# One matmul in place of three for the summary row, with its one-hot table made in the first stage

### Which function is being tuned?

```python
def _L0_xattn_ref(Z, kv, decay, W_in, b_in, W_out, b_out, gamma, beta):
    K = sigmoid(decay)
    x = einsum('btd,ed->bte', kv, W_in) + b_in
    # scan over t: s = K * s + x[t]; states holds every s
    proj = einsum('btd,ed->bte', states, W_out) + b_out
    summary = mean(proj, axis=1, keepdims=True)      # (32, 1, 512)
    y = Z + summary                                  # Z: (32, 100, 512)
    mu = mean(y, axis=-1, keepdims=True)
    var = mean((y - mu) ** 2, axis=-1, keepdims=True)
    return (y - mu) / sqrt(var + LN_EPS) * gamma + beta

x = x + tanh(g_xattn[0]) * _L0_xattn_ref(_layernorm(x), ctx_2048, ...)
x = x + tanh(g_ffn[0]) * _L0_ffn_ref(_layernorm(x), ...)   # mixture of experts
```

### What does the change do?

The summary is computed three times over, on partitions 0 to 31, 32 to 63 and 64 to 95, by a matmul whose stationary operand holds three copies of the transposed rows. Each third keeps one of the three terms. The one-hot table has three copies on the same 96 partitions, and one matmul of 96 rows per tile adds the terms. GpSimd makes the table at the end of its work in the first stage.

```diff
-            g["summary"] = l0.enter_context(nc.sbuf_tensor("summary", [B, 3, D], BF16))
+            g["summary"] = l0.enter_context(nc.sbuf_tensor("summary", [3 * B, D], BF16))
+            g["own"] = l0.enter_context(nc.sbuf_tensor("own", [3 * B, TOK], BF16))
...
+                def mark_own():
+
+                    st.did(pool.memset(own[:, :], 1.0))
+                    st.settle()
+                    for n in range(3):
+                        rows = own[n * B:(n + 1) * B, :]
+                        st.did(pool.affine_select(out=rows, in_=rows, compare_op=ALU.is_ge, fill=0.0,
+                                                  base=0, pattern=[[1, TOK]], channel_multiplier=-S))
+                    st.settle()
+                    for n in range(3):
+                        rows = own[n * B:(n + 1) * B, :]
+                        st.did(pool.affine_select(out=rows, in_=rows, compare_op=ALU.is_ge, fill=0.0,
+                                                  base=S - 1, pattern=[[-1, TOK]], channel_multiplier=S))
+                    st.settle()
...
                 repeat(pool, Steps(pool, None), 16, part, unroll=2)
+                mark_own()
...
-                act.activation(sumT[1][:, :, :], bank[5][:, 0:DC * B].rearrange("p (c b) -> p c b", c=DC),
-                               ACT.Copy).then_inc(fin_act, 1)
+                for n in range(3):
+                    act.activation(sumT[1][:, :, n * B:(n + 1) * B],
+                                   bank[5][:, 0:DC * B].rearrange("p (c b) -> p c b", c=DC),
+                                   ACT.Copy).then_inc(fin_act, 1)
...
-                st.did(dve.tensor_copy(summary[:, 0, :], sumrow[:, 1, :]))
+                st.did(dve.tensor_copy(summary[:, :], sumrow[:, 1, :]))
                 st.settle()
-                st.did(dve.tensor_tensor(left[:, :], sumrow[:, 1, :], summary[:, 0, :], ALU.subtract))
+                st.did(dve.tensor_tensor(left[:, :], sumrow[:, 1, :], summary[:, :], ALU.subtract))
                 st.settle()
-                st.did(dve.tensor_copy(summary[:, 1, :], left[:, :]))
+                st.did(dve.tensor_copy(mid[:, :], left[:, :]))
                 st.settle()
-                st.did(dve.tensor_tensor(summary[:, 2, :], left[:, :], summary[:, 1, :], ALU.subtract))
+                st.did(dve.tensor_copy(summary[B:2 * B, :], mid[B:2 * B, :]))
+                st.did(dve.tensor_tensor(summary[2 * B:3 * B, :], left[2 * B:3 * B, :], mid[2 * B:3 * B, :],
+                                         ALU.subtract))
...
-                st.did(pool.memset(own[:, :], 1.0))
                 st.settle()
-
-                st.did(pool.affine_select(out=own[:, :], in_=own[:, :], compare_op=ALU.is_ge, fill=0.0,
-                                          base=0, pattern=[[1, TOK]], channel_multiplier=-S))
-                st.settle()
-                pool.affine_select(out=own[:, :], in_=own[:, :], compare_op=ALU.is_ge, fill=0.0,
-                                   base=S - 1, pattern=[[-1, TOK]], channel_multiplier=S).then_inc(made, 1)
...
-                pe.wait_ge(made, 1)
...
-                        for n in range(3):
-                            ins = pe.matmul(bank[4 + j % 3][:, :], own[:, bass.ds(t * (GT * P) + j * P, P)],
-                                            summary[:, n, :], start=n == 0, stop=n == 2)
-                        ins.then_inc(own_ps, 1)
+                        pe.matmul(bank[4 + j % 3][:, :], own[:, bass.ds(t * (GT * P) + j * P, P)],
+                                  summary[:, :], start=True, stop=True).then_inc(own_ps, 1)
```

More of the change, by code:

```diff
@@ L192, in summary_phase @@
         amax, inv = sb("amax", [P, 32]), sb("inv", [P, 32])
-        bias2 = sb("bias2", [B, 2, D])
+        bias2 = sb("bias2", [3 * B, 2, D])
         WT = [sb(f"WT{k}", [P, DC, D]) for k in range(2)]
-        sumrow = sb("sumrow", [B, 2, D])
-        sumT = [sb(f"sumT{n}", [P, DC, B]) for n in range(2)]
-        left = sb("left", [B, D])
+        sumrow = sb("sumrow", [3 * B, 2, D])
+        sumT = [sb("sumT0", [P, DC, B]), sb("sumT1", [P, DC, 3 * B])]
+        left = sb("left", [3 * B, D])
+        mid = sb("mid", [3 * B, D], BF16)
+        own = g["own"]
         gains_in, bias_in, sq_in = sem("gains_in"), sem("bias_in"), sem("sq_in")
@@ L220, in _ @@
                     sp.dma_start(bias2[:, n, :],
-                                 src.rearrange("(a n) -> a n", a=1).to_broadcast([B, D])).then_inc(bias_in, 16)
+                                 src.rearrange("(a n) -> a n", a=1).to_broadcast([3 * B, D])).then_inc(bias_in, 16)
                 def load(t, k):
@@ L355, in _ @@
                 dve.wait_ge(bias_in, 32)
-                st.did(dve.tensor_scalar(bias2[:, 0, :], bias2[:, 0, :], wsum[0:B, 3:4], None, ALU.mult))
+                st.did(dve.tensor_scalar(bias2[:, 0, :], bias2[:, 0, :], wsum[0:3 * B, 3:4], None, ALU.mult))
                 st.settle()
                 for n in range(2):
+                    rows = 3 * B if n else B
                     dve.wait_ge(fin_ps, 1 + 2 * n)
-                    dve.tensor_tensor(sumrow[:, n, :], bank[6 + n][0:B, :], bias2[:, n, :],
+                    dve.tensor_tensor(sumrow[0:rows, n, :], bank[6 + n][0:rows, :], bias2[0:rows, n, :],
                                       ALU.add).then_inc(fin_dve, 1)
                 dve.wait_ge(fin_dve, 2)
-                st.did(dve.tensor_copy(summary[:, 0, :], sumrow[:, 1, :]))
+                st.did(dve.tensor_copy(summary[:, :], sumrow[:, 1, :]))
                 st.settle()
-                st.did(dve.tensor_tensor(left[:, :], sumrow[:, 1, :], summary[:, 0, :], ALU.subtract))
+                st.did(dve.tensor_tensor(left[:, :], sumrow[:, 1, :], summary[:, :], ALU.subtract))
                 st.settle()
-                st.did(dve.tensor_copy(summary[:, 1, :], left[:, :]))
+                st.did(dve.tensor_copy(mid[:, :], left[:, :]))
                 st.settle()
-                st.did(dve.tensor_tensor(summary[:, 2, :], left[:, :], summary[:, 1, :], ALU.subtract))
+                st.did(dve.tensor_copy(summary[B:2 * B, :], mid[B:2 * B, :]))
+                st.did(dve.tensor_tensor(summary[2 * B:3 * B, :], left[2 * B:3 * B, :], mid[2 * B:3 * B, :],
+                                         ALU.subtract))
             @block.tensor
@@ L428, in _ @@
                         for c in range(DC):
-                            ins = pe.transpose(bank[5][:, c * B:(c + 1) * B], sumrow[:, 0, c * P:(c + 1) * P],
+                            ins = pe.transpose(bank[5][:, c * B:(c + 1) * B], sumrow[0:B, 0, c * P:(c + 1) * P],
                                                ident[0:B, 0:B])
@@ L432, in _ @@
                     if n:
-                        pe.wait_ge(fin_act, 1)
+                        pe.wait_ge(fin_act, 3)
                     else:
@@ L436, in _ @@
                     for c in range(DC):
-                        ins = pe.matmul(bank[6 + n][0:B, :], sumT[n][:, c, :], WT[n][:, c, :],
+                        ins = pe.matmul(bank[6 + n][0:3 * B if n else B, :], sumT[n][:, c, :], WT[n][:, c, :],
                                         start=c == 0, stop=c == DC - 1)
@@ L467, in route_phase @@
 def route_phase(nc, g, x_f, gamma, beta, gate_w, ws_gate, ws_up, ws_down, x1_d, xs_d, pick_d, slots_d):
-    ident, gains, bank, summary = g["ident"], g["gains"], g["bank"], g["summary"]
+    ident, gains, bank, summary, own = g["ident"], g["gains"], g["bank"], g["summary"], g["own"]
     SUBS = [(0, 3), (3, 2)]
@@ L491, in route_phase @@
         gamma_b, beta_b = sb("gamma_b", [P, D]), sb("beta_b", [P, D])
-        own = sb("own", [B, TOK], BF16)
         before, ones = sb("before", [P, P], BF16), sb("ones", [P, P], BF16)
@@ L640, in constants @@
                                        ).then_inc(made, 1)
-                    pool.wait_ge(made, 3)
+                    pool.wait_ge(made, 2)
                 def part(t, _):
@@ L827, in part @@
                     if not later(t, 1):
-                        dve.wait_ge(made, 3)
+                        dve.wait_ge(made, 2)
                     for m, tiles in enumerate(HALVES):
```

### What did one profiled run look like?

The page is one execution under the profiler, slowest core; times in us unless marked ns, Lnnn a source line. Parts: engine busy times, 40 slices in busy tenths (PEclk is TensorE's granted clock), DMA queues, the critical chain, the costliest instruction groups (busy, mean ns, idle before and its releaser), DMA issues. The chain is left out here.

```text
span 2350.6 us, 35529 instructions
## 1 busy us (share of the span) xinstructions
PE 2099.9 (89%) x12062; PEld 1197.9 (51%) x12163; DVE 1558.6 (66%) x2651; ACT 642.5 (27%) x1263; POOL 659.7 (28%) x523
## 2 busy tenths in 40 slices
PE   6862898999699975899999999699999999999998
PEld 1221545555477753566666666344444444444443
DVE  8957666763378863555555563487777777787775
ACT  1112122212266651444344444111111111111110
POOL 4544444242022222443333332011111111111110
PEclk9985899999899996999999999799999999999999
DMA  8746233121377753343333332000000000000000
GB/s 276 239 142 221 89 113 126 45 84 47 128 251 252 254 182 86 108 132 105 114 106 109 107 113 67 30 14 27 27 27 13 27 27 27 18 22 27 27 22 9
DMA packets 134028, 225.51 MB, mean 96 GB/s; under 512 B 20486, under 2 KB 45062, under 8 KB 133968
## 3 DMA queue, kind: packets, MB, share of 16 engines
q1 hardware_dynamic: 111280, 179.54, 23.8%
q10 hardware_dynamic: 12544, 23.66, 3.2%
q0 software_dynamic: 10144, 21.53, 3.0%
HBM read 166.68 MB, written 62.70 MB: 98 GB/s over the span
## 5 line engine op out<-in xcount | busy, mean ns | idle before, releaser
L2079 PE MATMUL bank<-upT,xqT 128*128 128x512 bf16 x1152 | 272.9, 379 | 2.5
L2079 PE MATMUL bank<-gateT,xqT 128*128 128x512 bf16 x1173 | 272.2, 381 | 3.3 <-DVE xqT L2012 1.9
L2102 PE MATMUL bank<-downT,mhT 128*128 128x512 bf16 x1200 | 270.1, 382 | 3.3 <-issue 1.8
L1960 POOL TENSOR_TENSOR hq<-hr,hscale 128x1024 f32<-128x1024 f32 x50 | 95.6, 1912 | 562.8 <-DVE hr L2055 562.8
L1983 ACT ACTIVATE mact<-bank 128x512 f32<-128x512 f32 x100 | 59.8, 598 | 585.7 <-PE bank L2079 585.7
L2102 PEld LDWEIGHTS bank<-downT,mhT 128*128 128x128 bf16 x1200 | 118.0, 98 | 147.2 <-issue 5.8
L2079 PEld LDWEIGHTS bank<-upT,xqT 128*128 128x128 bf16 x1200 | 117.5, 98 | 142.0 <-issue 0.7
L2079 PEld LDWEIGHTS bank<-gateT,xqT 128*128 128x128 bf16 x1200 | 117.8, 98 | 128.7 <-issue 2.8
L1762 PE MATMUL bank<-xgT,wT 128*128 128x400 bf16 x768 | 134.2, 337 | 1.3 <-DVE xgT L1656 1.3
L2040 DVE TENSOR_TENSOR hraw<-mact,bank 128x512 f32<-128x512 f32 x100 | 68.3, 683 | 99.6 <-ACT mact L1983 99.6
L1330 PE MATMUL bank<-xsT,gu 128*128 128x256 bf16 (+1 forms) x1152 | 130.5, 275 | 0.9 <-DVE xsT L1254 0.8
(11 more groups left out here) (263 smaller groups left out, 3839.4 us busy)
## 6 DMA issues: line engine op xcount, KB each, us to landing
crow<-in_ctx SPq DMA_DIRECT2D x32, 512.0 KB, 5.6
arow<-in_ctx ACTq DMA_DIRECT2D x32, 512.0 KB, 3.8
gu_raw<-in_L_ffn_w_gate SPq DMA_DIRECT2D x16, 704.0 KB
gu_raw<-in_L_ffn_w_up SPq DMA_DIRECT2D x16, 704.0 KB
slots_d<-zeros SPq DMA_DIRECT2D x4, 2048.0 KB, 13.7
xs<-slots_d SPq DMA_DIRECT2D x16, 512.0 KB
down_raw<-in_L_ffn_w_down SPq DMA_DIRECT2D x16, 512.0 KB
eout_d<-eo SPq DMA_DIRECT2D x32, 256.0 KB, 2.1
```

What stands on the lines that cost most here:

```text
L1960: pool.tensor_tensor(blocks(hq[:, :]), blocks(hr[:, :]), wide(hscale[:, :], MXB), ALU.mult).then_inc(hdq_done, 1)
L2079: ins = pe.matmul(bank[2 * u + v][:, :], xqT[k][:, a, c, :], w[:, h, c, i0:i0 + D], start=n == 0, stop=n == 11)
L2102: ins = pe.matmul(bank[6][:, :].rearrange("p (r q) -> p r q", r=4), hT[:, a, c, :], downT[:, h, 2 * j + c // 4:16:4, c % 4, :], start=n == ...
```

### How long did it take before?

| what | value |
|---|---|
| time, median of three runs | 2350.99 us (2350.71 to 2351.56) |
| span of the profiled execution | 2350.6 us |
| TensorE busy over the span | 2099.9 us, 89% |
| VectorE busy over the span | 1558.6 us, 66% |
| GpSimd busy over the span | 659.7 us, 28% |
| first stage, 0 to 162 us: TensorE, VectorE, GpSimd busy | 124.05, 139.45, 71.21 us |
| 162 to 190 us: TensorE, VectorE, GpSimd busy; TensorE's granted clock | 7.35, 18.14, 20.85 us; 0.52 |
| 376 to 440 us: TensorE, VectorE, GpSimd busy; TensorE's granted clock | 59.41, 45.60, 29.57 us; 0.96 |

### Did it help?

Run time stayed within half a per cent, up by 0.28%.

The changed kernel takes 2358.73 us (median of 15 runs, 2353.28 to 2361.68) against 2351.52 us for the kernel before on the same chips (15 runs, 2347.5 to 2353.85). The ratio is 1.0028, 95% interval 1.0020 to 1.0036: slower by about 6.6 us by the ratio, 7.2 us between the medians, outside the range of 2344.5 to 2353.5 us and on the other side of no change.

A forecast was written before the change was run, and what follows sets the result against it. The prediction took the engines' meeting at the first stage's end and TensorE in the second stage's five groups as bounds: 2351.0 + 4.8 - 7.3, about 2348.5 us, range 2344.5 to 2353.5 us.

The forecast's parts named there:

- a start 4.8 us later: End of the first stage: the second stage starts about 4.6 us later, plus some tenths; 4.8 us in the sum.
- 7.3 us back from the matmuls: TensorE in the second stage's five groups: ten fewer matmuls per group, 5.5, 1.2 and 0.6 us, together 7.3 us.
- GpSimd would become the last engine: First stage's end: GpSimd's memset and six selects take 19.8 us, ending near 165.9 us, after VectorE.
- ends near 162.6 us, before GpSimd: First stage's end: VectorE's chain, with about one more copy and ScalarE's three evictions, ends near 162.6 us.
- some tenths for sharing: First stage's end: GpSimd sharing with VectorE may add some tenths of a us to the 4.6 us delay.
- The one way to a slower kernel: VectorE stretches selects to 3.5 us, second stage about 9 us later, half the matmuls' gain lost: 2356 us; slower, chance 0.14.
- Its other half: Second stage's groups, in the slower case: VectorE's fixed chain takes back half of the matmuls' gain.
- Removing the table from the second stage returns nothing: Second stage: moving the table out gains nothing, since VectorE waits there for the first tokens, not for GpSimd.
- 5.5 of them in the last three groups: Last three groups of the second stage: TensorE runs almost without a gap, so 5.5 us of 6.5 count.

### Why was the prediction wrong?

The main cause of the 6.6 us: the second stage begins 7.5 us later (169.80 in place of 162.28 us), and the matmuls removed from it give back nothing that could be measured. The start is late because the six selects keep GpSimd until 166.88 us and hold VectorE's split of the summary row beside them until 168.91 us. With the table made by two selects and copied by DMA, the stage began at 165.38 us and the kernel took 2351.36 us, level with before. Forecast were a start 4.8 us later and 7.3 us back from the matmuls. Both failed, and the second, a gain of 7.3 us that measured as none, is the larger error.

**GpSimd would become the last engine, at 165.9 us, and the stage would start 4.6 us later.** GpSimd's part was nearly right: the selects, 2.84 to 2.92 us each on the three ranges of 32 partitions, ended at 166.88 us, 0.6 us of it because the loop before ended later. The first step that failed is that VectorE's chain "ends near 162.6 us, before GpSimd", with some tenths for sharing. VectorE ended at 168.91 us, last. Its cast of data in SBUF took 2.40 us in place of 0.41, its subtraction 3.22 in place of 0.68; together 4.5 us longer. When the split's data was moved from SBUF to PSUM, with all six selects left beside it, the same operations took 0.69 to 0.70 us and the stage began at 167.91 us, GpSimd being last as forecast. So 5.6 us of the 7.5 us are there with GpSimd last and VectorE not held, and 1.9 us are VectorE's excess over GpSimd. The Trainium skill, page "SBUF — State Buffer", section "Who interferes with whom", says that a copy, cast or `tensor_scalar` in a two-port mode contends with GpSimd for a shared pair of SBUF ports, as does a `tensor_tensor` with both inputs in SBUF with a GpSimd instruction that reads SBUF, and that whoever issues first has the pair for its whole instruction while the other waits. The trace agrees: the held cast and subtraction ended 0.3 and 0.6 us behind the end of a select (163.89 and 166.88 us).

**The one way to a slower kernel, at 2356 us, was named the wrong way round.** It had VectorE stretch the selects to 3.5 us each, for a start 9 us later. The selects stayed at 2.84 to 2.92 us; they stretched VectorE. That its 9 us lie near the 7.5 us measured is luck. Its other half, that VectorE's chain in the groups takes back half of the matmuls' gain, had the mechanism right and too small a size.

**VectorE's and ScalarE's extra work was taken as 1.2 us** (an end near 162.6 in place of 161.38 us). The wider chain costs 1.4 to 3.1 us by itself: with two selects the stage began at 163.65 to 165.38 us. The difference is TensorE's clock in the last eight matmuls of the stage, 3.67 us or 5.37 us. In the changed kernel's trace the granted clock was 0.50 from 157 to 159 us, the lower level of 1.2 GHz, after TensorE had waited 0.70 us for three evictions in place of 0.37 us for one; with the same evictions it stayed at full in another run, so this part varies. In the changed kernel it hardly matters: with those matmuls at 3.67 us and the six selects in place the stage still began at 169.46 us.

**Removing the table from the second stage returns nothing.** Right: with only the table of the kernel before moved into the first stage, the kernel took 2351.46 us, ratio 1.0000, and VectorE still waited for its tokens there.

**The matmuls would return 7.3 us, 5.5 of them in the last three groups, where TensorE "runs almost without a gap".** This is the second step that failed, and the larger. With the table made by two selects and copied, one matmul per tile gave 2351.36 us and three gave 2351.21 us, and groups two to five took 310.7 and 310.8 us. The 0.22 us per matmul was right (three take 0.82 us, nine 2.11 us), but TensorE does not set the groups' length alone: its fourth tile's matmul waits for VectorE's first addition, which hangs on an inverse root in GpSimd's queue behind ten scatters. In the fourth group it began 11.35 us after the group's first in the changed kernel and 11.37 us before; the 1.3 us freed ahead of it became wait (2.7 in place of 1.4 us). After the longer wait the granted clock fell in two of the last three groups (0.79 from 412 to 420 us in the fourth): 12 matmuls took 3.20 us in place of 2.12 us, which takes back the four matmuls freed behind the wait, 0.9 us. When the root was moved ahead of the last two scatters, in the kernel with two selects, the wait fell to 0.21 us or none, the four groups lost 11.6 us and the kernel took 2341.64 us. The trace of before had the sign of it: in its fourth group the last six matmuls, at 409.66 us, had already waited 1.36 us for VectorE's addition.

What stays open: about 3 us between the medians of the changed kernel and the one with two selects, beyond the 4.4 us at the stage's start. They seem to lie behind the start, for with the removed matmuls put back beside the six selects the stage began only 0.3 us sooner than in the changed kernel (169.46 us) and the median was 3.5 us lower (2355.23 us), though the intervals of the two overlap. Single executions of one kernel spread over 3.5 to 9.5 us. In the profiled ones the granted clock fell in different stretches of the second stage: the last stretch of the fifth group, up to its ranking, took 14.0 us with the clock at 1.00 and 16.8 us at 0.80, and the 16.8 us stand in the trace of the fastest kernel too.

### What carries over to other kernels?

Before work is laid into an idle stretch of GpSimd, look at what VectorE does in that stretch on SBUF alone: here such operations waited for a select of 2.84 us to end, and a chain of dependent ones advanced by one per select. A PSUM operand took the hold away, and so did two selects with a DMA copy, which were over before the chain began. Work removed from a busy engine counts for nothing where the engine then waits for another: follow that wait to the engine that ends it, and read the queue of that engine too. Here moving one small operation ahead of two scatters in each group was worth 9.7 us, and removing fifty matmuls nothing that could be measured.

### What did the runs show of the hardware?

- A memset of 3,200 bf16 elements per partition on GpSimd took 2.75 us on 32 partitions and 2.76 us on 96.
- A VectorE cast of 96 x 512 float32 to bf16 took 0.42 us from SBUF with no select beside it. Beside GpSimd's selects it took up to 2.96 us from SBUF and 0.69 us from PSUM.
- The hold goes both ways to a small degree: where VectorE's held subtraction ran on for 0.5 us into the next select, that select took 3.19 us in place of 2.84 us.
